# Three pairs of exponential buffers, and a head's rows placed by columns in two parts

**Profiler page.** One profiled execution on the slowest core, in us unless ns is written; L12 is line 12 of the kernel. 1 busy time (PEld: TensorE's weight loads), 2 busy tenths in 40 slices (PEclk: granted clock), 3 DMA queues, 4 the chain that ended last, 5 costly groups with the idle time before them and its releaser, 6 DMA issues. The chain is left out here.

```text
span 1123.0 us, 26419 instructions
## 1 busy us (share of the span) xinstructions
PE 1012.6 (90%) x10372; PEld 803.6 (72%) x10372; DVE 894.7 (80%) x1554; ACT 788.8 (70%) x994; POOL 735.8 (66%) x604
## 2 busy tenths in 40 slices
PE   3684999999999999999999999998994988999997
PEld 2453777787787877778778777787874756877775
DVE  7774699899898999979998899995642656888887
ACT  3453778687787777868777787786883657877775
POOL 3455699899998889879998998986889310000000
PEclk9887899999999999989999999999997989999999
DMA  8377335618437264470834627357224461041000
GB/s 226 116 230 169 65 73 85 143 23 149 86 72 149 29 137 92 67 155 5 153 81 78 134 25 156 64 92 171 79 95 151 169 132 21 11 74 59 27 11 10
DMA packets 135726, 108.44 MB, mean 97 GB/s; under 512 B 113289, under 2 KB 117906, under 8 KB 128562
## 3 DMA queue, kind: packets, MB, share of 16 engines
q1 hardware_dynamic: 135602, 106.76, 43.3%
HBM read 37.33 MB, written 18.94 MB: 50 GB/s over the span
## 5 line engine op out<-in xcount | busy, mean ns | idle before, releaser
L441 POOL TENSOR_TENSOR prob_lo<-prob,prob_hi 128x512 f16<-128x512 f32 x480 | 560.1, 1193 | 84.8 <-ACT prob L842 84.0
L841 ACT ACTIVATE prob_hi<-psA 128x1024 f16<-128x1024 f32 (+1 forms) x288 | 281.5, 978 | 179.0 <-PE psB L1161 58.4
L573 DVE TENSOR_REDUCE mxp<-psB 128x1 f32<-128x512 f32 (+3 forms) x640 | 349.8, 601 | 40.0 <-PE psB L1104 19.9
L842 ACT ACTIVATE prob<-psA 128x1024 f32<-128x1024 f32 (+1 forms) x288 | 280.5, 974 | 0.0
L1127 PE MATMUL psA<-Qx,Kx 69*128 69x512 f32 (+3 forms) x640 | 244.4, 386 | 25.8 <-ACT prob L842 14.7
L1157 PE MATMUL psB<-v,prob_hi 128*128 128x65 f16 x2176 | 235.9, 194 | 1.8 <-POOL prob_lo L441 1.7
L1157 PEld LDWEIGHTS psB<-v,prob_hi 128*128 128x128 f16 x2176 | 201.9, 97 | 47.8 <-issue 38.8
L1159 PE MATMUL psB<-v,prob_hi 128*128 128x64 f16 x2176 | 234.8, 196 | 0.0
L1161 PE MATMUL psB<-v,prob_lo 128*128 128x65 f16 x2176 | 233.2, 192 | 0.0
L1130 PE MATMUL psA<-Ql,Kl 128*128 128x512 f32 (+3 forms) x640 | 232.0, 373 | 0.0
L1099 PE MATMUL psB<-Kx,Qx 68*128 68x512 f32 (+3 forms) x640 | 201.4, 410 | 18.5 <-DMA Qx<-qk_parts 15.8
(11 more groups left out here) (176 smaller groups left out, 1431.8 us busy)
## 6 DMA issues: line engine op xcount, KB each, us to landing
Kl<-qk_parts SPq DMA_DIRECT2D x64, 256.0 KB, 6.2
Ql<-qk_parts SPq DMA_DIRECT2D x64, 256.0 KB, 6.2
Kx<-qk_parts SPq DMA_DIRECT2D x32, 256.0 KB
Qx<-qk_parts SPq DMA_DIRECT2D x32, 256.0 KB
v<-v_scratch SPq DMA_DIRECT2D x32, 256.0 KB, 6.2
att_scratch<-att SPq DMA_DIRECT2D x16, 512.0 KB, 6.6
v_scratch<-prob_hi SPq DMA_DIRECT2D x16, 256.0 KB, 2.8
v_scratch<-prob_lo SPq DMA_DIRECT2D x16, 256.0 KB, 3.4
```

The source lines that it names most:

```text
L441: engine.tensor_tensor(strip(prob_lo, h, j), prob[:, j % 4, c0:c1], strip(prob_hi, h, j), ALU.subtract).then_inc(s_pl[LOW_BY[j]], 1)
L573: red = dve.tensor_reduce(mxp[:, qt, k0 // TB:k0 // TB + 1], ring(k)[:, col:col + w], AX.X, ALU.max)
L841: act.activation(prob_hi[:, 2 * n:2 * n + 2, :].rearrange("p a b -> p (a b)")[:, c0:c1], scores, ACT.Exp)
L842: act.activation(prob[:, 2 * (p % 2):2 * (p % 2) + 2, :].rearrange("p a b -> p (a b)")[:, c0:c1], scores, ACT.Exp).then_inc(s_exp, 1)
```

**Timings so far.**

| | us |
|---|---|
| median of 3 runs | 1136.94 |
| lowest, highest | 1122.92, 1138.88 |
| profiled execution, its own time | 1124.81 |
| its span | 1123.0 |
| TensorE matmuls busy | 1012.6 (90%) |
| VectorE busy | 894.7 (80%) |
| ScalarE busy | 788.8 (70%) |
| GpSimd busy | 735.8 (66%) |

**Computes.**

```python
h = _layernorm(x) * (1 + ca) + sa
qkv = einsum('bsd,dhf->bshf', h, w_qkv) + b_qkv
q, k, v = split(qkv, 3)                    # q and k are rotated by position
scores = einsum('bhqd,bhkd->bhqk', q, k) / sqrt(f)
scores = where(causal == 0, -1e9, scores + alibi)
attn = einsum('bhqk,bhkd->bhqd', softmax(scores), v)
x = x + ga * (einsum('bshd,hdm->bsm', attn, w_out) + b_out)
h = _layernorm(x) * (1 + cb) + sb
probs = sigmoid(h @ Wg + bg); weights = probs * (probs > 0.5)
u = relu(einsum('td,edh->eth', h, W1) + b1)
x = x + gb * einsum('te,etd->td', weights, einsum('eth,ehd->etd', u, W2) + b2)
```

**Modification.**

`prob` gets six strips in place of four, and ScalarE waits for the subtractions of three pairs back. To make room the split output weights move into the upper half of `hTh` and `hTl`, and GpSimd writes the third block there only after the last output projection. The placement of head h + 2 is split by columns: keys below 1024 and queries below 1536 in part 0, the rest in part 1. Part 0 of the high operands is issued ahead of the row of maxima, once 15 of the 18 score pairs of head h are done and three blocks are split; part 1 and both parts of the low operands follow behind it. The row maxima of the next head start on part 0 alone, and wait for part 1 at the first bank that reads its columns. The last score of a head no longer waits for the low parts of head h + 2.

```diff
+NP = 3
-KX, KQ = 96, 128
+KX, KQ = 96, 256
...
+PARTS = [((0, 2 * TB), (0, 3 * TB)), ((2 * TB, T), (3 * TB, T))]
+EARLY_PAIRS = max(n // 2 for n, s in enumerate(STRIPS) for g in s[1] if g[0] * P < 2 * TB or s[0] < NB - 1) + 1
+LATE_MAX = min(m for m, segments in enumerate(MAXES)
+               if any(k0 + w > 2 * TB or qt * P >= 3 * TB for qt, k0, w, _, _ in segments))
...
-        prob = sb("prob", [P, 4, TB], F32)
+        prob = sb("prob", [P, 2 * NP, TB], F32)
...
-        wo_hi = sb("wo_hi", [P, 8 * D], F32R)
-        wo_lo = sb("wo_lo", [P, 8 * D], F32R)
+        wo_hi, wo_lo = hTh[:, 2 * TB:4 * TB], hTl[:, 2 * TB:4 * TB]
...
-                g, i = (h, p - 2) if p >= 2 else (h.plus(-1), p - 2 + NPAIR)
+                g, i = (h, p - NP) if p >= NP else (h.plus(-1), p - NP + NPAIR)
...
-                act.activation(prob[:, 2 * (p % 2):2 * (p % 2) + 2, :]...[:, c0:c1],
+                act.activation(prob[:, 2 * (p % NP):2 * (p % NP) + 2, :]...[:, c0:c1],
                                scores, ACT.Exp).then_inc(s_exp, 1)
...
+                if b == 2:
+                    pool.wait_ge(s_pr, NU)
                 pool.tensor_copy(hTh[:, c], h2[b % 2]).then_inc(s_h2h, 1)
...
                 if m == 0:
+                    wait(pe, s_ke[g.par], g.turns(KX))
+                if m == LATE_MAX:
                     wait(pe, s_kx[g.par], g.turns(KX))
...
-                if p == NPAIR - 1 and placing_next:
-                    wait(pe, s_lo, h.plus(2).count(NB, NB))
...
+            def place_high(g, part):
+                k, n = g.par, index(g)
                 hi = qk_parts[k][:, 0, :]
+                signal = (s_ke, s_kx)[part][k]
+                wait(sp, s_sc, g.count(NPAIR, (EARLY_PAIRS - 2 * NPAIR, -NPAIR)[part]))
+                wait(sp, s_lo, g.count(NB, (NB - 1, NB)[part]))
+                (k0, k1), (q0, q1) = PARTS[part]
+                for rows, side, c in ((Kx, 0, slice(k0, k1)), (Qx, 1, slice(q0, q1))):
+                    sp.dma_start(rows[DH:KA, k, c].bitcast(F32), ext_dram[n, side, :, c].bitcast(F32)).then_inc(signal, 16)
+                for i in range(2):
+                    for rows, src, c in ((Kx, ROWS_K[i], slice(k0, k1)), (Qx, ROWS_Q[i], slice(q0, q1))):
+                        sp.dma_start(rows[quarter(i), k, c].bitcast(F32), hi[src, c].bitcast(F32)).then_inc(signal, 16)
...
+            def place_low(g, part):
+                (k0, k1), (q0, q1) = PARTS[part]
...
                 if maximum:
                     load_values(h.plus(1))
+                if placing:
+                    place_high(h.plus(2), 0)
+                if maximum:
                     g = h.plus(1)
                     wait(sp, s_neg, g.count(1, 1))
                     sp.dma_start(Qx[KA:KM, g.par, :].bitcast(F32), negm[:].bitcast(F32)).then_inc(s_mrow[g.par], 16)
                 if placing:
-                    place_high(h.plus(2), attend)
-                    place_low(h.plus(2))
+                    place_high(h.plus(2), 1)
+                    place_low(h.plus(2), 0)
+                    place_low(h.plus(2), 1)
```

More of the change, by code:

```diff
@@ L85 @@
     RING += _new
-assert len(RING) % NR == 0
+assert len(RING) % NR == 0 and NPAIR % NP == 0
 def ring_before(k, projecting, projected):
@@ L354, in build @@
         s_v = [sem("values_loaded_0"), sem("values_loaded_1")]
+        s_ke = [sem("high_operands_placed_early_0"), sem("high_operands_placed_early_1")]
         s_kx = [sem("high_operands_placed_0"), sem("high_operands_placed_1")]
@@ L440, in weights_low @@
             wait(engine, s_pv, h.count(NS, j - 8 + 1))
-            engine.tensor_tensor(strip(prob_lo, h, j), prob[:, j % 4, c0:c1], strip(prob_hi, h, j),
+            engine.tensor_tensor(strip(prob_lo, h, j), prob[:, j % (2 * NP), c0:c1], strip(prob_hi, h, j),
                                  ALU.subtract).then_inc(s_pl[LOW_BY[j]], 1)
@@ L559, in low_block @@
                 if b == 0:
+                    wait(dve, s_ke[g.par], g.plus(-2).turns(KX))
                     wait(dve, s_kx[g.par], g.plus(-2).turns(KX))
@@ L632, in output_weights @@
                     dve.wait_ge(s_woh, 1)
-                    dve.tensor_tensor(wo_lo[:], wo_f, wo_hi[:], ALU.subtract).then_inc(s_wo, 1)
+                    dve.tensor_tensor(wo_lo, wo_f, wo_hi, ALU.subtract).then_inc(s_wo, 1)
             def slot(h, attend, maximum, placing, projecting):
@@ L825, in high @@
                 if b == 0:
+                    wait(act, s_ke[g.par], g.plus(-2).turns(KX))
                     wait(act, s_kx[g.par], g.plus(-2).turns(KX))
@@ L841, in exponentiate @@
                 act.activation(prob_hi[:, 2 * n:2 * n + 2, :].rearrange("p a b -> p (a b)")[:, c0:c1], scores, ACT.Exp)
-                act.activation(prob[:, 2 * (p % 2):2 * (p % 2) + 2, :].rearrange("p a b -> p (a b)")[:, c0:c1],
+                act.activation(prob[:, 2 * (p % NP):2 * (p % NP) + 2, :].rearrange("p a b -> p (a b)")[:, c0:c1],
                                scores, ACT.Exp).then_inc(s_exp, 1)
@@ L852, in slot @@
                         act.wait_ge(s_wo, 1)
-                        act.copy(wo_hi[:], wo_f).then_inc(s_woh, 1)
+                        act.copy(wo_hi, wo_f).then_inc(s_woh, 1)
                     if attend and p + EXP_LEAD < NPAIR:
@@ L1110, in turn_maxima, with score @@
                 pe.transpose(ring(k)[0:NT, 0:P], mx[:], eye[:]).then_inc(s_mt, 1)
-            def score(h, p, placing_next=False):
+            def score(h, p):
                 if p == 0:
@@ L1190, in slot @@
                         if p + SCORE_LEAD < NPAIR:
-                            score(h, p + SCORE_LEAD, placing)
+                            score(h, p + SCORE_LEAD)
                         elif maximum:
@@ L1420, in load_values @@
                                  ).then_inc(s_v[g.par], 16)
[L1422 to L1433, removed]
-                hi = qk_parts[k][:, 0, :]
-                for n in range(2):
-                    for rows, src in ((Kx, hi[ROWS_K[n], :]), (Qx, hi[ROWS_Q[n], :])):
-                        sp.dma_start(rows[quarter(n), k, :].bitcast(F32), src.bitcast(F32)).then_inc(s_kx[k], 16)
@@ L1439, in place_low @@
-            def place_low(g):
+            def place_high(g, part):
+                k, n = g.par, index(g)
+                hi = qk_parts[k][:, 0, :]
+                signal = (s_ke, s_kx)[part][k]
[7 more added lines that the diff above has]
+                        sp.dma_start(rows[quarter(i), k, c].bitcast(F32), hi[src, c].bitcast(F32)).then_inc(signal, 16)
@@ L1440, in place_low @@
+            def place_low(g, part):
                 k = g.par
                 hi, lo = qk_parts[k][:, 0, :], qk_parts[k][:, 1, :]
[L1442 to L1446, removed]
+                (k0, k1), (q0, q1) = PARTS[part]
+                for i in range(2):
+                    first, second = quarter(i), quarter(2 + i)
+                    for rows, at, src, of, c in ((Kl, first, lo, ROWS_K[i], slice(k0, k1)), (Kl, second, hi, ROWS_K[i], slice(k0, k1)),
+                                                 (Ql, first, hi, ROWS_Q[i], slice(q0, q1)), (Ql, second, lo, ROWS_Q[i], slice(q0, q1))):
+                        sp.dma_start(rows[at, k, c].bitcast(F32), src[of, c].bitcast(F32)).then_inc(s_kq[k], 16)
@@ L1455, in slot @@
                 if attend and not maximum:
+                    sp.wait_ge(s_ke[1], KX * H // 2)
                     sp.wait_ge(s_kx[1], KX * H // 2)
@@ L1492, in _ @@
                     sp.wait_ge(s_alibi_st, 16)
-                    place_high(first, False)
+                    sp.wait_ge(s_set, POOL_ONES)
+                    place_high(first, 0)
+                    place_high(first, 1)
                 if t == PLACE_LOW_AT:
-                    place_low(first)
+                    place_low(first, 0)
+                    place_low(first, 1)
                 if t == NT - 1:
-                    place_high(first.plus(1), False)
+                    place_high(first.plus(1), 0)
+                    place_high(first.plus(1), 1)
                 sp.wait_ge(s_vcopy_a, t + 1)
@@ L1512, in _ @@
             sp.wait_ge(s_vproj, NT)
-            place_low(first.plus(1))
+            place_low(first.plus(1), 0)
+            place_low(first.plus(1), 1)
             slots(slot)
```

**Effect.** The changed kernel took 1096.26 us in the median of 5 runs (1095.59 to 1104.03), the kernel before 1127.98 us in the median of 5 (1122.92 to 1138.88). Ratios and intervals here compare fast runs and are not the quotients of the medians shown. The profiled execution of the changed kernel took 1104.03 us with a span of 1102.2 us, the longest of the five.

A forecast was written before the change was run, and what follows sets the result against it. TensorE was taken to set the pace, so only its waits could come off: 12 + 6 = 18 us, taken as 14 us after some returned as GpSimd waits. The forecast was 1,119 us, range 1,103 to 1,135 us.

The forecast's parts named there:

- the wait for placed rows: TensorE's matmuls waiting for the placed Qx rows, 11.1 us from 150 to 800 us; nearly all to go, about 12 us.
- The exponential wait: TensorE waiting for ScalarE's exponential, 10.5 us from 150 to 800 us; a third buffer pair to remove about half, 6 us.
- What returned: Part of the 18 us gain coming back as waits for GpSimd, already 90% busy, leaving 14 us.
- The way to slower: Early pieces queue ahead of the maximum row; first scores wait 2 us, 30 us in all: 1,153 us; over 2% slower 0.07.

**Why the prediction fell short.**

**Outcome.** The forecast was 1,119 us, a gain of 14 us from about 1,124 to 1,137 us. The kernel before, 1,136.94 us in the first three runs, came to 1127.98 us over five. Medians taken side by side gave gains of 31.7 us (1127.98 to 1096.26) and 31.3 us (1129.88 to 1098.55). Faster was right in direction; the forecast gain was less than half of the measured one.

**Main cause, shown.** TensorE sets the pace in the heads, and at the start of nearly every head's row maxima (12 waits in 14 heads) it stood until the transfers had placed the rows of that head. Splitting the placement by columns, with a first part sent before the last score, took that wait away, and with it the falls of TensorE's clock that followed. With the split placement alone, without the third pair of buffers, the kernel took 1100.5 us beside 1129.88 us before, 29.4 of the 31.3 us. In the traces the stretch of 14 heads went from 653.92 to 633.52 us by it: TensorE's idle time from 24.8 to 13.8 us, 11 us, and the stretches at a clock of 0.50 (1.2 GHz) from 17.0 us to none, which an estimate puts at half, 8.5 us. Idle time and clock make 19.5 of the 20.4 us.

**The step that failed: idle time was counted at its own length.** The sum was 12 us for the wait for placed rows and 6 us for the exponential, and nothing for what comes behind an idle stretch; the prediction held that "only what TensorE waits for can come off the end". In the kernel before, TensorE idled for 1.8 of 4 us at the start of one head and then ran at 0.50 instead of 1.00. A wait for later transfers, put into the maxima of three heads of the changed kernel, settled it: 7.1 us of waiting made the 14 heads 14.5 us longer, and the clock fell behind the waits of 2.53 and 2.94 us, not behind the one of 1.66 us. The stretch that the sum rests on, 600 to 760 us, is one without a fall. The Trainium skill (TensorE: Matmul & The Clock Gate, section HAM oscillation) tells of a matmul kernel in which the wait for each transfer throttles the array again, and (section Terms) puts the penalty at about the throttled time times one minus the clock's ratio. By that, 17.0 us times 0.5 is an estimated 8.5 us; the trace agrees in size, as TensorE's busy time in the heads fell by 9.4 us with the split placement alone (629.13 to 619.77).

**The baseline spread goes with the clock.** The 16 us between runs of the kernel before were taken as noise around the gain. In one set of 11 runs its spans went from 1117.5 us at a mean granted clock of 0.963 to 1133.3 us at 0.950. Span times the missing clock is 41.3 and 56.7 us, so the clock accounts for about 15 of the 15.8 us. The same product is about 50 us in that set's median run (1128.1 us at 0.956) and about 35 us in the median runs with the split placement alone beside it (1098.7 us at 0.967 and 0.970), so in the timed runs the clock may carry some 15 of the 29.4 us, more than the 8.5 us that the profiled executions show in the heads. Where it fell in the runs that were not profiled is not known. The changed kernel's six runs beside them lie within 1.6 us, 1097.4 to 1098.95, but it is not free of this spread: of its first five runs the profiled one took 7.7 us more than the next, and its clock was 0.82 over the 156 us ahead of the heads, where a later profiled run of 1098.95 us had 0.86. The gain in the medians is larger than the 20.8 us between the two profiled executions because the profiled one before, 1124.81 us, was quicker than the median, and the changed one, 1104.03 us, the slowest of its five.

**The wait for placed rows: right.** That nearly the whole of it would go, about 12 us, was right: 11.1 us from 150 to 800 us before, none after. The reason given was half right. Starting the maxima on the first columns alone adds nothing in the heads: with all of them waiting for both parts, the 14 heads took 633.30 us against 633.15. What counts, as the rows suggest, is how much is left to send after the last score; this was not tried apart. Before, 1,024 KB of high rows and then the low rows went out at once, with the DMA engines at 1.0 busy and 229 GB/s; after, 384 KB of high rows are left (two key pieces of 32 rows by 1024 columns, two query pieces of 32 by 512, 4 bytes each), and they land before they are wanted. The Trainium skill (Perfetto Trace Analysis, DMA Optimizations) says that some pieces of a split transfer may start sooner, and that the task as a whole may end sooner if the DMA engines are generally idle. The trace agrees with a qualification: over 600 to 760 us of the kernel before they were 44% busy, but full just when the rows were wanted, and the first part went out ahead of that burst.

**The exponential wait: the wrong sort of gain.** The third pair of buffers was credited with half of TensorE's wait for the exponential, 6 us. It removed the whole wait, 10.5 us, and is worth 2.0 us: 1098.55 with it, 1100.5 without it. Under the old placement it cost, if by less than 2%: with the buffers alone the kernel took 1136.88 us against 1131.44 us (ratio 1.0109, 1.0035 to 1.0184). TensorE came sooner to rows not yet placed and waited 19.8 us for them in place of 11.1. Its idle time in all stayed about the same, 23.1 us against 24.8, but it spent 37.5 us of the heads at a clock of 0.50 in place of 17.0, and the heads took 13.1 us more. What sets the time of the heads with the split placement, mostly 45.6 us from one to the next and the same to 0.4 us over 14 heads with two pairs or three, was not found; TensorE's busy time is 7 us longer with three pairs than with two (627.08 against 619.77) for the same matmuls. The Trainium skill (Trainium Kernel Development and Optimization, Performance Expectations) calls matmul busy time a bad metric for how close a kernel is to roofline, and the traces are in line with it: it rose by 7 us where the time did not change.

**What returned.** Four us of the 18 were held back for waits of TensorE for GpSimd. They did appear, 5.2 us at the matmuls and 20.1 us at the weight loads, but with either number of buffers the heads take as long, so no loss can be put to them.

**The way to slower did not come.** The fear was that the early pieces would queue ahead of the row of maxima and delay each head's first score, for 1,153 us. They did not delay it: in one head they were issued by 611.5 us, the row went at 612.3 us, and over all heads the row landed in 1.9 us, 1.8 before.

**A misreading that cost nothing.** The six transfers of the high operands were said to take 2.6 us to issue in a head of some 40 us. That is from the first start to the last; with the last one they took 3.8 us (627.58 to 631.39), and the heads of the kernel before came 46 to 50 us apart in most cases.

**Left open.** The columns placed early, the halves of the low operands and the last score, which no longer waits for the low parts two heads on, were changed together and were not tried apart.

**What to carry to other kernels.**

Where TensorE sets the pace, look at the granted clock in short windows behind each of its waits, in more than one head: here two waits of 2.5 and 2.9 us made their heads 7.2 and 5.5 us longer, and behind some shorter ones the clock fell too, so that removing 11 us of waits brought about 20 us in the profiled executions. Where the runs of a baseline spread by 1.4% and their mean clock moves with them, the clock is worth a look before the spread is called noise. Take away the last wait in a chain first: more buffers in front of a late transfer only made TensorE come to it sooner, and made the kernel about 1% slower.

**What the runs showed of the hardware.**

The falls are not certain. Near 210, 303, 395 and 680 us of the kernel before, TensorE waited 0.8 us for the exponential and then 0.9 to 1.2 us for placed rows, and the clock stayed at 1.00; near 489 and 585 us it waited 0.8 and then 1.1 and 0.9 us, and the clock fell to 0.50. In the windows shown above where all 16 DMA engines were busy with what were mainly copies within SBUF, of the kernel before and of the one with the buffers alone, they moved 219 to 238 GB/s. A full share alone does not tell the rate: behind one of the waits put back, a share of 1.35 went with 93 GB/s. The Trainium skill (DMA: Bandwidth & Descriptors, Where 436 GB/s comes from) gives a ceiling of 435.2 GB/s for the ports; these copies moved about half of that by the profile's count. Why, no run here shows.
